# Local transformer stream: ScalarE, VectorE and GpSimd loop over pairs of tiles instead of over layers

**Profiler page.** How to read it: one execution, slowest core, us unless ns; L and a number is a source line. 1 busy time by engine, 2 the same in 40 slices (tenths; PEclk the granted TensorE clock), 3 DMA queues, 4 the chain that set the end, 5 groups by cost and what they waited for, 6 DMA issues and landing times. The chain is left out here.

```text
span 3774.2 us, 106557 instructions
## 1 busy us (share of the span) xinstructions
PE 2763.9 (73%) x41202; PEld 1955.3 (52%) x41203; DVE 2892.7 (77%) x5796; ACT 2966.5 (79%) x5772; POOL 770.7 (20%) x522
## 2 busy tenths in 40 slices
PE   5366666655666666568888888888888888888886
PEld 3144444444444444445666666566566656666654
DVE  5899988999998989877667776677676767767773
ACT  3899999999999999937777777677677767777773
POOL 0000000000000000023443333334334333343330
PEclk7555656666556556579999999999999999999998
DMA  0000000000000000012222222222222222122221
GB/s 22 6 7 7 7 7 7 7 7 7 7 7 7 7 6 7 3 63 52 56 60 66 51 55 64 57 56 53 64 58 52 65 52 59 48 69 54 58 49 35
DMA packets 93449, 134.94 MB, mean 36 GB/s; under 512 B 32496, under 2 KB 34544, under 8 KB 92784
## 3 DMA queue, kind: packets, MB, share of 16 engines
q1 hardware_dynamic: 93168, 131.76, 14.1%
HBM read 20.49 MB, written 1.05 MB: 6 GB/s over the span
## 5 line engine op out<-in xcount | busy, mean ns | idle before, releaser
L423 ACT ACTIVATE junk_act<-scores,points 128x1024 bf16<-128x1024 f32 x512 | 581.0, 1139 | 21.1 <-DVE points L500 21.1
L358 PE MATMUL ps<-k_stack,q_stack 72*128 72x512 bf16 x512 | 232.1, 572 | 423.5 <-DMA k_stack<-k_parts 229.8
L371 PE MATMUL ps<-q_stack,k_stack 72*128 72x128 bf16 x2048 | 408.9, 288 | 180.4 <-ACT exps_t_a L438 176.9
L1496 ACT ACTIVATE exps_b<-ps,less_max,rnorm_q_scaled 128x64 f32<-128x64 f32 x1536 | 465.5, 442 | 6.3 <-DVE less_max L1649 4.2
L1164 POOL TENSOR_TENSOR k_cos<-k_normed,rotary_scaled 128x1024 f32<-128x1024 f32 x96 | 226.3, 2358 | 1058.7 <-PE ps L1262 1029.2
L373 PE MATMUL ps<-minus_ident,drops 128*128 128x128 bf16 x2048 | 412.3, 289 | 0.0
L371 PEld LDWEIGHTS ps<-q_stack,k_stack 72*128 72x128 bf16 x2048 | 274.4, 135 | 257.4 <-issue 243.0
L1244 PE MATMUL ps<-w_qkv,x_tile 128*128 128x512 f32 x768 | 368.9, 604 | 23.2 <-DMA w_o<-b_wo 16.0
L438 ACT ACTIVATE exps_t_a<-ps 128x512 f32<-128x512 f32 x512 | 282.4, 589 | 98.2 <-PE ps L373 98.1
L470 DVE TENSOR_SCALAR_CACHE_REDUCE scores<-ps 128x1024 f32<-128x1024 f32 x256 | 309.6, 1218 | 36.2 <-PE ps L358 35.8
L657 POOL COPY v_head<-v_a 128x64 f32<-128x64 f32 x32 | 7.6, 238 | 1559.1 <-PE ps L386 1528.9
(11 more groups left out here) (207 smaller groups left out, 6631.3 us busy)
## 6 DMA issues: line engine op xcount, KB each, us to landing
v_windows<-v_tok SPq DMA_DIRECT2D x1536, 64.0 KB
w_qkv<-b_wqkv SPq DMA_DIRECT2D x18, 512.0 KB, 3.6
q_stack<-q_parts SPq DMA_DIRECT2D x288, 16.0 KB
k_stack<-k_parts SPq DMA_DIRECT2D x288, 16.0 KB
w_o<-b_wo SPq DMA_DIRECT2D x6, 512.0 KB, 3.5
w<-b_w SPq DMA_DIRECT2D x6, 341.0 KB, 3.0
w<-b_w SPq DMA_DIRECT2D x6, 192.0 KB, 2.7
x<-x_t SPq DMA_DIRECT2D x1, 1024.0 KB, 4.9
```

Of the source, the lines that this page charges most:

```text
L358: mm = nc.tensor.matmul(ps[:, BANK * (2 * (j % 2) + h):BANK * (2 * (j % 2) + h + 1)], qs[:, n % SLOTS, P * j:P * (j + 1)], ks[:, n % SLOTS ...
L371: nc.tensor.matmul(out, ks[:, n % SLOTS, P * c:P * (c + 1)], qs[:, n % SLOTS, P * j:P * (j + 1)], start=True, stop=False)
L423: nc.scalar.activation(junk_a[:, j % 2, :], S[:, g, j, :], ACT.Sign, bias=at, accum_out=cnt[:, g, k, j:j + 1]).then_inc(s_ct, 1)
L1496: ins = nc.scalar.activation(pe_[:, h, :], ps[:, at:at + 2 * WIN], ACT.Exp, bias=less[:, h:h + 1], scale=rq[:, t % 2, h:h + 1])
```

**Timings so far.**

- time, median of 3: 3770.98 us
- profiled execution: its time, its span: 3776.06 us, 3774.2 us
- busy over the whole span: PE, DVE, ACT, POOL: 73%, 77%, 79%, 20%
- 2380 to 2740 us (360 us of the stream): PE, DVE, ACT, POOL busy: 307.57, 251.33, 264.36, 132.35 us
- granted TensorE clock in that stretch: 0.98

**Reference program.**

```python
x = L0_attn_x                                    # (2, 1024, 128)
xn = _layernorm(x)
x + _L0_attn_ref(xn, ...) + _L0_ffn_ref(xn, ...)

def _L0_attn_ref(x, ...):                        # 16 heads of 8; the 716 largest scores of a row
    scores = einsum('bhqd,bhkd->bhqk', q, k) * D ** (-0.5)
    topk_vals, topk_idx = jax.lax.top_k(scores, int(0.7 * T))
    attn = softmax(full_like(scores, -10000.0).at[..., topk_idx].set(topk_vals))
    return (attn @ v) @ out_w.T + out_b

def _L0_ffn_ref(x, ...):                         # a local transformer, 6 layers, 16 heads of 64, windows of 32
    for i in range(DEPTH):
        x = attn_layer(shift_tokens(x), Wqkv[i], q_scale[i], k_scale[i], Wo[i]) + x
        x = ffn_layer(shift_tokens(x), ln_g[i], ln_b[i], W1[i], b1[i], W2[i], b2[i]) + x
    return x
# attn_layer: l2norm of q and k, rotary tables times the layer's scales, softmax over a window and
# the one before it, output projection; ffn_layer: layer norm, gated GELU
```

**Modification.** ACT, DVE and POOL use the driver that PE has: three pairs written out, a loop whose body is one pair of tiles (u from 3 to 45), the rest written out. Since a tile's place within its layer is now known only by the register, the columns of the two streams, the rotary rows, the window flags and the slots of v are addressed with `ds(...)` of an expression of `u`. The counts awaited are written in `u` and `d` (0 or 1 within the pair). In the sync engine the load of the next layer's rotary scales moves from period 1 to period 6, and is also made in the last layer, since GpSimd's `next_rotary` now runs one for one with its tiles. No arithmetic on data and no order of work within a tile changes.

```diff
@@ shared by the engines: the new helpers and driver (the old driver, layers, stays for the sync engine) @@
+        tile = lambda u, d: PAIR * u + d
+
+        def ring_count(table, step, what, u, d):
+
+            if isinstance(u, int):
+                return table[what, tile(u, d)]
+            return table[what, TILES + d] - step * TILES + step * PAIR * u
+
+        def emptied_by_pair(what, u, d, i):
+
+            return ring_count(PLACE, 10, what, u, d) + i + 1 + CREDIT
+
+        def exists(u, d):
+
+            return not isinstance(u, int) or 0 <= tile(u, d) < ALL
+
+        def filled_by_pair(what, u, d, i):
+
+            return ring_count(FILLS, 8, what, u, d) + i + 1 + 2
+
+        def behind(u, k):
+
+            return u - k if not isinstance(u, int) or 0 <= u - k < GROUPS_B else None
+
+        def layer(u, d):
+
+            return (tile(u, d)) // TILES
+
+        def pairs(eng, prologue, pair):
+            FIRST, LAST = 3, ALL // PAIR - 2
+            prologue()
+            for u in range(FIRST):
+                pair(u)
+            with eng.Fori(FIRST, LAST) as u:
+                pair(u)
+            for u in range(LAST, GROUPS_B + 4):
+                pair(u)
...
+                    if t == 6:
+                        sp.wait_ge(s_rot, 4 + TILES * l + QT)
+                        sp.sem_inc(M["passed"], 1)
+                        weights_scales(l + 1 if more else l)
...
-                    if t == 1 and more:
-                        sp.wait_ge(s_rot, 4 + 8 * l)
-                        sp.sem_inc(M["passed"], 1)
-                        weights_scales(l + 1)
...
-                def next_rotary(l, t):
-
-                    pool.wait_ge(s_sc, 16 * (l + 2))
+                def next_rotary(u, d):
+
+                    pool.wait_ge(s_sc, 16 * layer(u, d + QT) + 16)
                     pool.sem_inc(M["passed"], 1)
-                    nc.gpsimd.tensor_tensor(rot_l[:, :, t % QT, :], rot[:, :, t % QT, :], scales[:],
+                    at = lambda x: x[:, :, ds(tile(u, d) % QT, 1), :].rearrange("p a q e -> p (a q) e")
+                    nc.gpsimd.tensor_tensor(at(rot_l), at(rot), scales[:],
                                             ALU.mult).then_inc(s_rot, 1)
...
-                prologue()
-                FIRST, LAST = 3, ALL // PAIR - 2
-                for u in range(FIRST):
-                    pair(u)
-                with pe.Fori(FIRST, LAST) as u:
-                    pair(u)
-                for u in range(LAST, GROUPS_B + 4):
-                    pair(u)
+                pairs(pe, prologue, pair)
...
-                def stage(l, t):
-
-                    n, at = TILES * l + t, (t % QT) * P
-                    act.wait_ge(s_fo, GROUPS_L * (l + t // TILES) + t % TILES // PAIR + 1)
+                def stage(u, d):
+
+                    n = tile(u, d)
+                    b, at = n // QT % B, n % QT * P
+                    act.wait_ge(s_fo, u + d // PAIR + 1)
                     act.sem_inc(M["passed"], 1)
                     act.wait_ge(s_v, 2 * n + 2)
                     for lo, sh in ((0, 1), (64, 0)):
-                        nc.scalar.copy(xst[lo:lo + 64, t % 2, :],
-                                       xa[lo:lo + 64, t % TILES // QT, at + sh:at + sh + P]).then_inc(s_xst, 1)
-
-                def halo(l, t):
-
-                    n, p = TILES * l + t, t % 2
+                        src = xa[lo:lo + 64, ds(b, 1), ds(at + sh, P)].rearrange("p b t -> p (b t)")
+                        nc.scalar.copy(xst[lo:lo + 64, d % 2, :], src).then_inc(s_xst, 1)
...
-                def v_out(l, t):
-                    n, p = TILES * l + t, t % 2
+                def v_out(u, d):
+                    n, p = tile(u, d), d % 2
 
                     act.wait_ge(s_v2[p], 128 * (n - p) - 256 + V2_CREDIT)
                     act.wait_ge(s_v2[1 - p], 128 * (n + p) - 256 + V2_CREDIT)
                     act.sem_inc(M["passed"], 1)
                     for i in range(2):
                         act.wait_ge(s_v, 4 + 2 * n + i + 1)
-                        out_of_ring(i, vt[:, t % V_SLOTS, i, :])
-
-                def turned_out(what, l, t, dst):
+                        out_of_ring(i, vt[:, ds(n % V_SLOTS, 1), i, :])
...
+                def pair(u):
+                    one, two = (behind(u, k) for k in (1, 2))
+                    for d in range(PAIR):
+                        if exists(u, d + 2):
+                            squares(u, d + 2, 1)
+                        if exists(u, d + 1):
+                            halo(u, d + 1)
+                        if exists(u, d + 3):
+                            stage(u, d + 3)
+                        if exists(u, d - 1):
...
+                pairs(act, prologue, pair)
...
-                def rotated_q(l, t):
-
-                    n = TILES * l + t
+                def rotated_q(u, d):
+
+                    n = tile(u, d)
                     st = Steps(dve, s_1, N_STEPS * n)
                     q = ps[:, 0:2 * BANK].rearrange("p (h e) -> p h e", e=BD)
-                    if t % TILES < QT and (t >= TILES or not isinstance(l, int) or l > 0):
-                        dve.wait_ge(s_rot, 4 + 8 * (l + t // TILES - 1) + t % TILES + 1)
+                    if exists(u, d - QT):
+                        dve.wait_ge(s_rot, 4 + n - QT + 1)
                         dve.sem_inc(M["passed"], 1)
                     dve.wait_ge(s_sq, 2 * n + 1)
-                    st.did(V.tensor_tensor(rq_cos[:], q, rot_l[:, 0, t % QT:t % QT + 1, :].to_broadcast([P, BH, BD]), ALU.mult))
+                    st.did(V.tensor_tensor(rq_cos[:], q, rot_l[:, 0, ds(n % QT, 1), :].to_broadcast([P, BH, BD]), ALU.mult))
                     for a in range(2):
                         st.did(V.tensor_tensor(
                             rq_sin[:, :, H2 * a:H2 * (a + 1)], q[:, :, H2 * (1 - a):H2 * (2 - a)],
-                            rot_l[:, 1, t % QT:t % QT + 1, H2 * a:H2 * (a + 1)].to_broadcast([P, BH, H2]), ALU.mult))
-
-                def rotated_q_sum(l, t):
-
-                    n = TILES * l + t
-                    if within(l, t - 2):
-                        dve.wait_ge(s_f, filled(TQ_, l, t - 2, 1))
+                            rot_l[:, 1, ds(n % QT, 1), H2 * a:H2 * (a + 1)].to_broadcast([P, BH, H2]), ALU.mult))
...
-                def added(l, t):
-
-                    b, at = t % TILES // QT, (t % QT) * P
-                    dve.wait_ge(s_y, TILES * l + t + 1)
-                    x = lambda s: s[:, b, at + 1:at + 1 + P]
+                def added(u, d):
+
+                    n = tile(u, d)
+                    b, at = n // QT % B, n % QT * P
+                    dve.wait_ge(s_y, tile(u, d) + 1)
+                    x = lambda s: s[:, ds(b, 1), ds(at + 1, P)].rearrange("p b t -> p (b t)")
                     V.tensor_tensor(x(xb), x(xa), ring(0)[:, 0:P], ALU.add).then_inc(s_yo, 1)
...
-                layers(dve, prologue, period)
...
+                pairs(dve, prologue, pair)
```

More of the change, by code:

```diff
@@ L1143, in _ @@
                 layers(sp, prologue, period)
-                for s in s_wq + (s_wv, s_wo, s_sc):
+                for s in s_wq + (s_wv, s_wo):
                     sp.wait_ge(s, 16 * DEPTH)
+                sp.wait_ge(s_sc, 16 * (DEPTH + 1))
                 sp.wait_ge(s_wf, 64 * DEPTH)
@@ L1186, in layer_normed, with rotated @@
                                             ALU.mult, ALU.add).then_inc(s_xn, 1)
[L1188 to L1191, removed]
+                def rotated(u, d):
+                    rotated_k(u, d)
+                    if exists(u, d + QT):
+                        next_rotary(u, d)
                 def prologue():
@@ L1200, in prologue @@
                     rotated(0, 1)
[L1202 to L1208, removed]
+                def pair(u):
+                    for d in range(PAIR):
+                        m = behind(u, 2)
+                        if d == 1 and m is not None:
+                            layer_normed(m)
+                        if exists(u, d + 2):
+                            rotated(u, d + 2)
+                pairs(pool, prologue, pair)
             @block.tensor
             def _(pe):
[L1212 to L1230, removed]
                 def free(what, u, d, i):
-                    pe.wait_ge(s_c, emptied(what, u, d, i) - 2)
+                    pe.wait_ge(s_c, emptied_by_pair(what, u, d, i) - 2)
                 def project(u, d, which):
@@ L1376, in pair @@
                 def pair(u):
-                    one, two, three = (u - behind if not isinstance(u, int) or 0 <= u - behind < GROUPS_B else None
-                                       for behind in (1, 2, 3))
+                    one, two, three = (behind(u, k) for k in (1, 2, 3))
                     for d in range(PAIR):
@@ L1382, in pair @@
                                                                ((s_xc, 0, one), (s_rd, 0, two)))[d] if m is not None]
-                        if within(u, d):
+                        if exists(u, d):
```

(161 more changed lines are left out.)

128 lines of the change are left out of this document (61 added, 67 removed).

**Estimate beforehand.** The prediction took the stream as bounded by a chain of waits among PE, ACT and DVE. 39 more jumps at 4.61 us add 180 us: 3771 + 180 = 3951 us, forecast as 3950 us, range 3758 to 3985 us.

**Effect.** The edit cost 1.3% of the run time.

The changed kernel takes 3820.91 us (median of 4 runs, 3817.19 to 3823.9), against 3770.8 us of the kernel before beside it: a ratio of 1.0132 with a 95% interval of 1.0115 to 1.015, 50 us more. The forecast was 3950 us: the right side, and a cost more than three times too large. The time lies inside the stated range (3758 to 3985 us), but only because the range spans two cases of which neither came true.

What follows compares the result with a forecast made beforehand.

Steps and rivals of the forecast that it cites:

- two cases: Loop jumps: either each costs the same, giving 3951 us, or DVE's gap vanishes and the old gaps go, giving 3757 us.
- each jump of the loop costs the same: Loop jumps move from once a layer to once a pair: 39 more add 39 x 4.61 = 180 us.
- 4.61 us: Extra time of the pair with DVE's jump, 47.30 us, over an ordinary pair, 42.69 us; taken as each jump's cost.
- 5.75 us: Gap before q_cos at DVE's jump over a layer, in which DVE waits for nothing.
- this case: DVE's short body is still at hand at the jump: gap vanishes, 3757 us; faster by over 0.2% had chance 0.24.
- third case: In between: only ACT still stalls at its jumps, at most 39 x 2.5 = 98 us, partly covered by its waits.
- rival forecast: DVE's gap vanishes and three old gaps go: 3771 - 3 x 4.61 = 3757 us; faster by over 0.2%, chance 0.24.
- 17.0 us: Total claimed for DVE's gaps before q_cos at the three jumps over a layer.
- Extra register work may add some microseconds: Register work for the addresses may add some microseconds; no figure was put in the forecast's sum.

Runs made afterwards that it cites:

- both edits: The changed kernel with GpSimd's rotary instructions moved to after its layer norm step and constant columns in DVE's two additions: 3768.26 us against 3772.81 us (ratio 0.9994).

**Why the prediction was right in its direction and wrong in its size.**

**The step that failed: that each jump of the loop costs the same.** The forecast took 4.61 us from a pair in which DVE jumped back over a body of 16 tiles, and multiplied it by 39 more jumps, 180 us. With a body of one pair, DVE's gap at the jump is 0.44 us: q_cos, its first rotary instruction, starts 0.92 us after the start of the last product of the MLP ahead of it, where it started 0.40 us after it before, so 0.52 us more for a turn: the 0.27 us that pass behind the branch, and register work, that for its own operands included. The gap's size belongs to the long body (967 to 969 instructions that DVE executes): from the end of the branch to DVE's next instruction pass 3.04 to 3.27 us there and 0.27 us with a body of one pair, and with DVE alone back on a body of 16 tiles 2.85 to 3.06 us came back at its three jumps. The 5.75 us held a second pause of 2.3 to 2.55 us, two instructions behind the first, which the other two kernels with the long body do not have; its cause was not sought. The queue that fetches instructions moved 92 packets between 2000 and 3400 us before, 18 with all engines on pairs, and 53 with DVE alone back on the long body. The Trainium skill (Runtime: NRT & Kernel Launch, Instruction fetch mechanics) says that a taken branch stalls for a fetch when its target is not in the two pages held. The traces agree: with DVE's loop placed so that its 137 instructions lie across a page's end, and still within two, the gap is 0.40 us and the one run took 3821.14 us, as without. The prediction named this case and the right evidence for it, that PE's loop over pairs shows no idle time at its turn, but gave it the smaller chance. Its third case, that only ACT stalls, did not come either: ACT shows no gap of its own at the turn.

**The cost of a turn over a layer was itself mis-sized.** The 4.61 us compared a pair of 47.30 us with one of 42.69 us. The second held a collision with GpSimd (below) and a fall of the clock that the first did not. Against a pair without either, 41.4 us, the three turns cost 5.6, 5.9 and 5.6 us, and 1.7, 2.4 and 2.6 us more in the pair behind, because PE's idle 6.7 us there also lowers its clock. Windows of the kernel before (the column after POOL is the granted clock):

```profile
2712.00:2714.00 2.00, 1.75 (x8) 1.76 (x9) 1.92 (x3) 0.60 (x1) 0.00 (x0) 0.50 0.01 4
2714.00:2717.00 3.00, 3.00 (x6) 1.36 (x5) 2.77 (x2) 2.71 (x5) 0.00 (x0) 0.50 0.00 0
2717.00:2719.00 2.00, 2.00 (x12) 1.59 (x10) 0.00 (x0) 2.00 (x8) 0.00 (x0) 0.98 0.00 0
```

Three turns were thus worth 24 us, not 14, and the change saved all of it. The rival forecast, in which all long gaps vanish and nothing takes their place, should have been 3747 us and not 3757 us, and yet the kernel became slower. (The forecast gave DVE's gaps at three jumps as 17.0 us; the row counts four gaps, and those at the jumps are 5.43, 5.75 and 5.51 us, 16.7 in all. Nothing hangs on it.)

**The direction was luck.** The turns alone would have left the time as it was: 22 us for the short ones against 24 us saved. The kernel is slower by terms that the sum put at nothing or did not have.

**"Extra register work may add some microseconds" was mis-sized.** It was left out of the sum. With constant columns in DVE's two additions to the streams the changed kernel took 3802.0 us, 19 us less: the first addition had started 0.44 us after DVE's instruction ahead of it in place of 0.08, and PE waits for the second, which follows it. What makes it cost is its place: the register instructions run right behind a wait, on the engine the others wait for.

**What the prediction did not see in the diff.** GpSimd's rotary instruction now runs for every tile, not only for those of each layer's second half: 27 more of 43 looped pairs have it beside q_rotated, DVE's last rotary instruction. There DVE takes 1.66 us where it takes 1.23 us alone. The Trainium skill (SBUF — State Buffer, 🔬 SBUF: two separate sides) says that of a GpSimd instruction that reads SBUF and a DVE instruction with two inputs in SBUF the one that starts first holds a shared port to its end, and the other waits. The trace agrees in kind: q_rotated is the longer one when it starts 0.15 us after GpSimd's (0.43 us longer, where 0.58 us of GpSimd's 0.73 were left), and GpSimd's takes 1.80 us, not 0.73, where both start within 0.01 us of each other, and q_rotated is then 1.21 us. The collision also brings PE's gap ahead of the second tile's probabilities from 1.55 to 2.0 us in the kernel before, and to 2.1 us in the changed one. Behind that gap the granted clock fell to 0.50 in 33 of 41 pairs, 0.85 us each. With the rotary instructions moved behind the layer norm step the gap was 1.66 us, the clock fell in 6 of 41, and the kernel took 3782.1 us, 39 us less.

**The main cause of the 50 us** is that DVE loops over pairs: with DVE alone back on its loop over layers the kernel took 3774.3 us against 3772.8 us of the kernel before. It needs the collision and the clock to reach 50 us, though; these alone, with a rotary instruction for every tile in the kernel before, added only 6 us (3778.3 against 3772.3 us, an interval that includes no change). The account by pairs, from the traces, for 43 looped pairs:

| term | us |
|---|---|
| three turns of a layer gone: 7.3 + 8.3 + 8.2 | -24 |
| turn of a pair on DVE, 43 x 0.52 | +22 |
| addresses in DVE's additions, 43 x (42.51 - 42.02) | +21 |
| collisions with GpSimd, 27 more x 0.45 | +12 |
| falls of the clock, 18 more (33 for 15) x 0.85 | +15 |
| left over, 43 x (43.0 - 41.4 - 0.45 - 0.52 - 0.49) | +6 |
| sum; measured between the same marks: 1880.6 - 1826.5 | +52; +54 |

The 42.51 and 42.02 us are pairs at full clock with the rotary instructions moved, without and with constant columns. The terms are not independent: the addresses, the turn and the collision all lengthen the pair, and so change PE's gaps and the clock. No run takes away the turn alone, so its 22 us are read from the traces and not shown by an experiment, and the left-over 0.14 us of a pair was not placed. With addresses and rotary instructions both mended the kernel is at 3768.3 us, even with the kernel before; the turns of the pairs stand against those of the layers.

**What to carry to other kernels.**

A gap at a loop's turn is a price of that body and not of the jump: before multiplying it, look at a loop of the new size on any engine. Count the small things that a loop body adds on the engine the others wait for, since 0.5 us at a turn and 0.5 us of addresses behind waits, over 43 iterations, outweighed three stalls of 8 us, and choose the loop for each engine by itself: here two of three engines could loop over pairs at no measured cost. When a loop's body must be uniform, look for work that now runs in every iteration, and for whom it stands beside: an engine at 21% busy cost the kernel 39 us by where its 0.7 us lay, in part through TensorE's clock.

**What the runs showed of the hardware that was not expected.**

- TensorE's clock fell after gaps far shorter than the 6.7 us one. After gaps of 2.1 to 2.4 us (changed kernel) the granted clock went to 0.50 in 33 of 41 pairs, after 2.0 to 2.3 us (constant columns alone) in 24 of 41, after 2.0 us (kernel before) in 13 of 16, after 1.66 to 1.8 us (rotary instructions moved) in 6 of 41, and after 1.57 to 1.8 us (both edits) in 11 of 41. Twice it fell in the kernel before without the collision, after 1.56 and 1.38 us. It is not the gap's length alone that decides.
- DVE's stall at the jump over a long body is the same in three kernels: 2.85 to 3.27 us from the end of the branch to the next instruction, against 0.27 us over the short body (0.23 to 0.24 us with the loop's head at the other place). The kernel before alone has a second pause of 2.31 to 2.55 us, two instructions further, which makes its gaps 5.43 to 5.75 us. ACT's stall behind its branch is 2.7 to 2.8 us over the long body and 0.21 us over the short one, and GpSimd's 0.2 us over either.
- In the loop over pairs the clock fell in a pattern: four pairs with it, one without, over and over. With the rotary instructions moved every sixth pair had it for most of the stream.
